# The transposed row maxima move into the score ring's banks, and the filling matmuls leave the attention loop

## The chip, the cores and the metric

One Trainium2 chip, all 8 cores. The metric is the device time of the slowest core in microseconds. Before the change three runs gave 400.1, 400.96 and 401.11 us; the median is 400.96 us.

## The reference

One transformer layer in float32 on x of 4 x 2048 x 256:

```
x = x + attention(layernorm(x))         # 16 heads of 16, causal softmax, then a 256x256 projection
x = x + ffn(layernorm(x))               # ternary weights with a rank-16 addition, relu squared, 1024 hidden
scores = q k^T / 4, masked to the lower triangle;  probs = softmax(scores);  out = probs v
```

## The kernel before, in words

**Who does what.** Two cores share one of the four batch elements and take its 128-row tiles in turn, so a core owns 1024 query rows and sees all 2048 keys. Each core runs on its own: layer norm and the q, k, v projections (`build_qkv`), the attention (`build_attention`), then the feed-forward part (`build_mlp`). q and k go through DRAM and come back as stacks of rows in SBUF (`load_stacks`, one DMA of 128 KB for each of six places of a stack, L708).

**Attention.** The work is cut in 8 tasks (`TASKS`: 4 heads by 512 own queries); the first four, over the first 512 queries, have 5 steps each, the last four 13 steps each, 72 steps in all. A step is 128 keys by 512 queries by 4 heads. It has four banks: TensorE writes the scores of one head into a PSUM bank (`scores`, L1383), ScalarE takes the exponential into SBUF (`exponentials`, L1120). The three banks of `ps_s` form a ring: use n of the ring waits until use n - 3 is taken (semaphore `ring_taken`). Two steps later TensorE multiplies the probabilities with v into `ps_acc` (`values`, L1410).

**Row maxima.** The exponentials need each query's maximum, and that is had by forming the scores once more, the other way round: 144 items, 10 for each of the first four tasks and 26 for each of the last four. An item is two matmuls of 512 columns or more of fewer columns into one of the two slots of `ps_m` (`form_max`, L1362); VectorE reduces it (`reduce_max`, L1161, or L1168 with the causal window added). When all items of a task are reduced, VectorE finds the negated maxima and splits them in a high and a low part (`find_max`, `split_max`, L1180 to L1190). Three items later TensorE transposes them (`turn_max`, L1346), VectorE copies the result from PSUM (`turn_rows`, L1201), and SyncE stores it with two DMAs into the rows of the query stack (`store_rows`, L1034). Thereby the score matmuls subtract the maximum themselves. The transposed maxima occupy a slot of `ps_m` like an item, in the order `SLOT_USES`.

**The order of the work** is written out once (`plan`) and every engine goes through its own part of it in that order. An opening forms items 0 to 27 and turns the rows of tasks 0 and 1. Then come half-steps, two banks each: scores of two banks, mostly one item (two at a few half-steps), and the values of half a step. The rows of task 2 (named rows 2 here, and so on) stand after the second half of step 1, rows 3 after the first half of step 6, rows 4, 5, 6 and 7 after the first half of steps 18, 31, 44 and 57. After item 143 there are no items; the late weights are prepared there instead.

**SyncE's queue.** In the opening it loads stacks, then stores rows 0 and 1, then starts six q loads of the second 512 queries. It waits for rows 2 and stores them, and only then starts the twelve k loads (LOADS 7 and 8, 1.5 MB) which task 4's first item, item 40, waits for (`form_max`, `stack_in`). Item 40 stands in the first half of step 5.

**Filling matmuls.** `fill` (L362) issues matmuls of 128x128 by 512 columns whose result nobody reads. In the opening there are 8 at its start (`FIRST_FILLS`), 2 after each item, 6 ahead of each turned row and 12 at its end (`LAST_FILLS`). In the loop there is one ahead of each bank of steps 0 to 4 (`fills_of`, `FILLED_STEPS`, 20 in all), and four after each of the transposes of rows 2 to 7 (`TURN_FILLS`, 24 in all), which wait for the bank that the next scores use:

```python
if MAX_END[x] >= OPENING:
    bank = next_bank(at)
    pe.wait_ge(ring_taken, bank - BANKS + 1)
    fill(pe, keep["w_o"], ps_s[:, bank % BANKS], TURN_FILLS)
```

Of the kernel before, what the change touches and what calls it, by code (L numbers as in the profile page):

```python
# [9 lines left out]
ACT = mybir.ActivationFunctionType  # L10
AX = mybir.AxisListType

P = 128
# [18 lines left out]
GH = 4  # L32
# [126 lines left out]

SLOT_USES = [event for y in range(NM + ROWS_BEHIND) for event in max_events(y) if event[0] in ("item", "rows")]  # L160


def slot_use(what, x):

    return SLOT_USES.index((what, x))


def acc_piece(s):

    return 1 if s + 1 in TASK_END else 0 if s + 2 in TASK_END else None  # L170
# [42 lines left out]


def banks_taken(s):

    return GH * (s + 1)


def uses_before(k):  # L220

    return k // 2
# [100 lines left out]

WARM_FILLS, FIRST_FILLS, ITEM_FILLS, LAST_FILLS = 18, 8, 2, 12

ROW_FILLS, TURN_FILLS = 6, 4
FILLED_STEPS = 5


def fills_of(s, bank):  # L330

    return 1 if s < FILLED_STEPS else 0


def load_o(sp, scr, dst_o, dst_r, loaded, c):
# [663 lines left out]
def build_attention(nc, io, keep, scr, sh, lead):  # L999

    with ExitStack() as ctx:  # L1001
# [20 lines left out]
        def _(sp):  # L1022

            def store_rows(k):

                u, c = TASKS[k]
                stacks = sh.stacks(u)

                sp.wait_ge(slot_freed, slot_use("rows", k) + 1)
                for r in range(2):  # L1030
                    rows = slice(ROW * r + MARKED, ROW * r + MARKED + MROWS)
                    dst = stacks.q[rows, c, stacks.at(u, 0):stacks.at(u, PAIRS - 1) + 1]
                    src = max_rows[k % 2][r * MROWS * PAIRS * TT:(r + 1) * MROWS * PAIRS * TT]
                    sp.dma_start(dst.rearrange("a p (t q) -> a (p t) q", q=P).bitcast(F32), src.bitcast(F32)).then_inc(rows_in[k % 2], 16)  # L1034
# [69 lines left out]
        def _(act):  # L1104
# [3 lines left out]
            def exponentials(s, bank):  # L1108

                if bank == 0:  # L1110
                    if s >= RING:

                        act.wait_ge(pv_done, s - RING + 1)
                    if s == 0:
                        for n in range(NKC):
                            await_parts(act, sh, n)
                k = GH * s + bank

                act.wait_ge(ring_filled, k + 1)
                act.activation(probs[:, s % RING, bank], ps_s[:, k % BANKS], ACT.Exp).then_inc(ring_taken, 1)  # L1120

# [13 lines left out]
            for what, x in PLAN:  # L1135
                if what == "bank":
                    exponentials(*x)
                elif what == "values" and x[1] == 1 and acc_piece(x[0]) is not None:
                    copy_acc(x[0], acc_piece(x[0]))
                elif x == "split_first":  # L1140
                    copy_high(act, lead.o_t, lead.o_in[0], lead.o_scaled, lead.o_copied, 0)
                elif x == "norm_first":
                    lead.norm.take_root(act, 0)

        @block.vector
        def _(dve):

            def reduce_max(y):

                k, (kind, pieces) = MAXES[y]  # L1150
                use = slot_use("item", y)
                slot, p, t = use % SLOTS, pieces[0][0], pieces[0][1]
# [22 lines left out]
            def find_max(k):  # L1175


                dve.wait_ge(slot_freed, slot_use("item", MAX_END[k] - 1) + 1)
                found = maxes[k % 2][:, :, :, :, 0:SHARERS * (TASKS[k][1] + 1)]
                dve.tensor_reduce(neg_max[k % 2][:], found.rearrange("q r p t i -> q r (p t) i"),  # L1180
                                  AX.X, ALU.max, negate=True).then_inc(max_found, 1)

            def split_max(k):
# [7 lines left out]
                                   ALU.subtract).then_inc(max_parted, 1)  # L1191

            def turn_rows(k):

                use = slot_use("rows", k)

                dve.wait_ge(slot_filled, use + 1)
                if uses_before(k) > 0:

                    dve.wait_ge(rows_in[k % 2], 16 * ROWS * uses_before(k))  # L1200
                dve.tensor_copy(max_rows[k % 2][:], ps_m[0:MAX_ROWS, 2 * (use % SLOTS), 0:P]).then_inc(slot_freed, 1)  # L1201

# [89 lines left out]
            for what, x in PLAN:  # L1292
                if what == "item":
                    reduce_max(x)
                elif what == "found":
                    find_max(x)
                    split_max(x)
                elif what == "rows":
                    turn_rows(x)
                elif what == "invert":  # L1300
# [30 lines left out]
        def _(pe):  # L1331

            def await_slot(use):
# [4 lines left out]
                return use % SLOTS  # L1338

            def turn_max(k):  # L1340


                pe.wait_ge(max_parted, 2 * (k + 1))
                slot = await_slot(slot_use("rows", k))
                parts = max_parts[k % 2][:].bitcast(F32).rearrange("p r a x -> p (r a x)")
                pe.transpose(ps_m[0:MAX_ROWS, 2 * slot, 0:P], parts, keep["ident"][:]).then_inc(slot_filled, 1)  # L1346

            def form_max(y):

                k, (kind, pieces) = MAXES[y]  # L1350
                u, c = TASKS[k]
                stacks, slot = sh.stacks(u), await_slot(slot_use("item", y))
                if y in MAX_START:
# [13 lines left out]
            def scores(s, bank):  # L1367

                k, blocks = STEPS[s]
                u, c = TASKS[k]  # L1370
                stacks, use = sh.stacks(u), GH * s + bank
                if use >= BANKS:

                    pe.wait_ge(ring_taken, use - BANKS + 1)
                if s in TASK_START and bank == 0:

                    pe.wait_ge(rows_in[k % 2], 16 * ROWS * (uses_before(k) + 1))
                if fills_of(s, bank) > 0:
                    fill(pe, keep["w_o"], ps_s[:, use % BANKS], fills_of(s, bank))
                p, r = bank // 2, bank % 2  # L1380
                rows = slice(ROW * r, ROW * r + MARKED + MROWS)
                for j, q0, col, width in blocks:
                    last = pe.matmul(ps_s[:, use % BANKS, col:col + width], stacks.k[rows, stacks.at(u, p), j * P:(j + 1) * P],  # L1383
                                     stacks.q[rows, c, stacks.at(u, p), q0:q0 + width], start=True, stop=True, skip_group_check=True)
                last.then_inc(ring_filled, 1)
# [30 lines left out]
            def turn_low():  # L1416


                pe.wait_ge(slot_freed, len(SLOT_USES))

# [46 lines left out]

            def next_bank(at):

                s, bank = next(x for what, x in PLAN[at:] if what == "bank")  # L1470
                return GH * s + bank

            pe.wait_ge(sh.early_marks, 16 * MARK_LOADS)
            fill(pe, keep["w_o"], ps_acc[:], FIRST_FILLS)
            for at, (what, x) in enumerate(PLAN):
                if what == "bank":
# [5 lines left out]
                elif what == "rows":  # L1482
                    if MAX_END[x] < OPENING:
                        fill(pe, keep["w_o"], ps_acc[:], ROW_FILLS)
                    turn_max(x)
                    if MAX_END[x] >= OPENING:
                        bank = next_bank(at)

                        pe.wait_ge(ring_taken, bank - BANKS + 1)
                        fill(pe, keep["w_o"], ps_s[:, bank % BANKS], TURN_FILLS)  # L1490
                elif what == "values":
# [295 lines left out]
```

## Time and profile before

The profiled execution took 400.7 us, of which its slowest core, core 2, spans 399.0 us; the other 1.7 us lie around the span.

| what | value |
|---|---|
| median of three runs | 400.96 us |
| profiled execution, its slowest span | 400.7 us, 399.0 us |
| spans of the eight cores | 387.5, 392.5, 399.0, 396.9, 389.6, 396.7, 387.4, 397.9 us |
| PE / VectorE / ScalarE / GpSimd busy | 87% / 75% / 51% / 18% |
| mean granted TensorE clock of core 2 | 0.940 of 2.4 GHz |

A half-step in the loop is 1.2 to 1.3 us where nothing is in its way. The matmul durations of the trace overlap, so that a row of matmuls is read by the distance between the starts. The slices of the page are averages over stages with different limits: the opening lies at 67 to 120 us of core 2, the loop with items at 120 to 286, the loop without at 286 to 339, the feed-forward part behind it.

### The profile page before, as it was taken

What the parts mean: (1) busy time and instruction counts of PE and PEld (TensorE: products, weight loads), DVE (VectorE), ACT (ScalarE), POOL (GpSimd) and SP (SyncE); (2) the same over time, 40 slices, a digit from 0 to 9 for tenths busy, and PEclk for the clock granted to TensorE, in tenths of its full rate; (3) what the DMA queues carried; (4) which work ended last, traced back from release to release, by engine and by line L of the source; (5) the groups of instructions that cost most, each with busy time, mean ns of one, the idle gap of its engine ahead of it and who ended that gap; (6) DMA issues with size and microseconds to landing.
All of it is one profiled execution on the core that took longest, in us unless ns stands there. A gap on an engine that the chain in (4) does not pass through costs nothing. (4 is left out here: it accounts for less than half of the span.)

```text
span 399.0 us, 7198 instructions; the slowest of 8 cores (387.4 to 399.0 us)
## 1 busy us (share of the span) xinstructions
PE 347.4 (87%) x2801; PEld 203.0 (51%) x2801; DVE 298.1 (75%) x630; ACT 203.8 (51%) x378; POOL 72.0 (18%) x76
## 2 busy tenths in 40 slices
PE   6059994996599989999999999999999998858995
PEld 2048783453365544545444434444544445648984
DVE  2997981897466478998999899899588765455742
ACT  1014331000004457887987888788885675544370
POOL 5910000000000111111001000100116220172190
PEclk9559997999589999999999999999999999996999
DMA  6559979997150741142220000040048000030101
GB/s 152 129 60 265 164 161 223 177 148 139 33 75 6 106 57 55 29 95 70 58 54 3 2 30 2 24 122 2 3 95 230 21 2 2 28 105 3 53 2 53
DMA packets 23063, 30.30 MB, mean 76 GB/s; under 512 B 6360, under 2 KB 12344, under 8 KB 22868
## 3 DMA queue, kind: packets, MB, share of 16 engines
q1 hardware_dynamic: 21972, 28.78, 34.4%
q10 hardware_dynamic: 1056, 1.05, 1.1%
q8 instruction: 22, 0.36, 0.4%
q14 instruction: 13, 0.11, 0.1%
HBM read 20.01 MB, written 9.62 MB: 74 GB/s over the span
## 5 line engine op out<-in xcount | busy, mean ns | idle before, releaser
L1120 ACT ACTIVATE probs<-ps_s 128x512 f32<-128x512 f32 x288 | 156.8, 596 | 106.9 <-PE ps_s L1383 103.5
L1161 DVE TENSOR_REDUCE maxes<-ps_m 128x2 f32<-128x1024 f32 x80 | 96.8, 1220 | 24.1 <-PE ps_m L1362 23.4
L1410 PE MATMUL ps_acc<-probs,vs 128*32 128x256 f32 (+1 forms) x1280 | 91.5, 368 | 2.3 <-ACT acc_sb L1133 1.9
L1168 DVE CUSTOM_DVE_ANT_0 sums_masked<-ps_m,window 128x512 f32<-128x512 f32 (+1 forms) x128 | 73.4, 620 | 13.2 <-PE ps_m L1362 11.5
L1383 PE MATMUL ps_s<-qs,ks 58*128 58x512 f32 (+3 forms) x384 | 79.5, 413 | 0.0
L1362 PE MATMUL ps_m<-ks,qs 56*128 56x512 f32 (+3 forms) x416 | 68.0, 360 | 9.2 <-issue 7.7
L1092 POOL TENSOR_SCALAR_AFFINE_SELECT probs<-probs 128x512 f32<-128x512 f32 x32 | 21.0, 668 | 275.8 <-ACT probs L1120 275.8
L1383 PEld LDWEIGHTS ps_s<-qs,ks 58*128 58x128 f32 x384 | 36.6, 184 | 54.5 <-ACT probs L1120 41.1
L1362 PEld LDWEIGHTS ps_m<-ks,qs 56*128 56x128 f32 x416 | 38.9, 189 | 22.9 <-issue 12.5
L1410 PEld LDWEIGHTS ps_acc<-probs,vs 128*32 128x32 f32 x1280 | 26.8, 108 | 39.7 <-issue 24.6
L362 PE MATMUL ps_acc<-w_o 128*128 128x512 f32 x86 | 32.0, 487 | 5.7 <-PEq L753 5.7
L1585 POOL TENSOR_TENSOR hid<-square,hid 128x512 fp32r<-128x512 f32 x16 | 24.0, 1522 | 29.1 <-DVE square L1597 23.6
L362 PEld LDWEIGHTS ps_acc<-w_o 128*128 128x128 f32 x86 | 16.5, 220 | 13.5 <-issue 9.6
L362 PE MATMUL ps_s<-w_o 128*128 128x512 f32 x52 | 18.8, 442 | 0.3 <-PEq L1001 0.3
L960 PE MATMUL ps_t<-ident,xn 128*128 128x128 f32 x32 | 5.1, 312 | 15.4 <-DVE xn L508 15.4
L1597 DVE TENSOR_TENSOR square<-relu 128x512 f32<-128x512 f32 x12 | 13.2, 1096 | 5.1 <-ACT relu L1657 4.7
L931 ACT ACTIVATE probs<-ps_qk,b_qk 128x512 fp32r<-128x512 f32 x12 | 8.2, 686 | 10.8 <-PE ps_qk L236 10.8
L1657 ACT ACTIVATE relu<-ps_s 128x512 f32<-128x512 f32 x16 | 9.5, 596 | 7.2 <-PE ps_s L236 5.7
L234 PE MATMUL ps_qk<-xn_t,w_qkv 128*128 128x512 f32 x24 | 10.5, 437 | 2.7 <-DVE xn_t L595 2.7
L234 PE MATMUL ps_s<-mxn_t,w 128*128 128x512 f32 x32 | 12.7, 398 | 0.0
L960 PEld LDWEIGHTS ps_t<-ident,xn 128*128 128x128 f32 x32 | 4.3, 161 | 16.5 <-issue 14.9
L235 PE MATMUL ps_s<-mxn_t,w 128*128 128x512 f32 x32 | 12.6, 395 | 0.0
(139 smaller groups left out, 415.3 us busy)
## 6 DMA issues: line engine op xcount, KB each, us to landing
ks<-k_scr SPq DMA_DIRECT2D x48, 128.0 KB, 6.2
k_scr<-probs SPq DMA_DIRECT2D x8, 512.0 KB, 10.4
qs<-q_scr SPq DMA_DIRECT2D x24, 128.0 KB, 5.0
q_scr<-probs SPq DMA_DIRECT2D x4, 512.0 KB, 4.9
o_scr<-acc_sb SPq DMA_DIRECT2D x8, 256.0 KB, 2.4
ks<-k_marks_scr SPq DMA_DIRECT2D x4, 320.0 KB
x<-in_x SPq DMA_DIRECT2D x2, 512.0 KB, 7.5
x<-in_x ACTq DMA_DIRECT2D x2, 512.0 KB, 5.1
```

Of the source, the lines that this page charges most:

```text
L234: pe.matmul(out, sh, mh, start=start, stop=False)
L235: pe.matmul(out, sh, ml, start=False, stop=False)
L362: pe.matmul(bank, w_o[:, 0, 0, 0:P], w_o[:, 0].rearrange("p k d -> p (k d)"), start=True, stop=True, skip_group_check=True)
L1092: pool.affine_select(out=tile, in_=tile, compare_op=ALU.is_ge, fill=0.0, base=0, pattern=[[0, GH], [1, P]], channel_multiplier=-1).then_in ...
L1120: act.activation(probs[:, s % RING, bank], ps_s[:, k % BANKS], ACT.Exp).then_inc(ring_taken, 1)
L1161: last = dve.tensor_reduce(most[:, :, p, t, spot], ps_m[:, 2 * slot:2 * slot + 2], AX.X, ALU.max)
L1168: last = dve.tensor_tensor_reduce(sums_masked[:, use % SLOTS, r, 0:width], ps_m[:, 2 * slot + r, 0:width], window[:, windowed(t):windowed( ...
L1362: last = pe.matmul(ps_m[:, 2 * slot + r, col:col + width], stacks.q[rows, c, stacks.at(u, p), tt * P:(tt + 1) * P], stacks.k[rows, stacks. ...
L1383: last = pe.matmul(ps_s[:, use % BANKS, col:col + width], stacks.k[rows, stacks.at(u, p), j * P:(j + 1) * P], stacks.q[rows, c, stacks.at( ...
L1410: last = pe.matmul(ps_acc[h * VW:(h + 1) * VW, q0 + a - col:q0 + b - col], vs[:, j, GH * u + h], probs[:, s % RING, h, a:b], start=(s in T ...
L1585: pool.tensor_tensor(hid[:, 1, m], square[:, m], hid[:, 0, m].bitcast(F32), ALU.subtract).then_inc(low_done, 1)
L1597: dve.tensor_tensor(square[:, m], relu[:, m], relu[:, m], ALU.mult).then_inc(dve_squared, 1)
```

## The change

The rows leave the slots of `ps_m` and take a use of the score ring. The ring's uses are numbered in the plan's order over banks and rows together (`RING_USES`, 288 + 8 uses). TensorE transposes into the ring's next bank. ScalarE, no longer VectorE, copies the 32x128 result out, in plan order between its exponentials, and SyncE waits for that copy. The items number their slots by themselves. All 44 filling matmuls of the loop go, with the wait ahead of the four; `LAST_FILLS` goes from 12 to 16.

```diff
+RING_USES = {event: i for i, event in enumerate(event for event in plan() if event[0] in ("bank", "rows"))}
 def banks_taken(s):
-    return GH * (s + 1)
+    return RING_USES["bank", (s, GH - 1)] + 1
...
-WARM_FILLS, FIRST_FILLS, ITEM_FILLS, LAST_FILLS = 18, 8, 2, 12
-ROW_FILLS, TURN_FILLS = 6, 4
-FILLED_STEPS = 5
+WARM_FILLS, FIRST_FILLS, ITEM_FILLS, LAST_FILLS = 18, 8, 2, 16
+ROW_FILLS = 6
...
 # SyncE, store_rows
-                sp.wait_ge(slot_freed, slot_use("rows", k) + 1)
+                sp.wait_ge(ring_taken, RING_USES["rows", k] + 1)
...
 # ScalarE
+            def take_rows(k):
+                use = RING_USES["rows", k]
+                act.wait_ge(ring_filled, use + 1)
+                if uses_before(k) > 0:
+                    act.wait_ge(rows_in[k % 2], 16 * ROWS * uses_before(k))
+                act.copy(max_rows[k % 2][:], ps_s[0:MAX_ROWS, use % BANKS, 0:P]).then_inc(ring_taken, 1)
...
 # VectorE
-            def turn_rows(k):
-                use = slot_use("rows", k)
-                dve.wait_ge(slot_filled, use + 1)
-                if uses_before(k) > 0:
-                    dve.wait_ge(rows_in[k % 2], 16 * ROWS * uses_before(k))
-                dve.tensor_copy(max_rows[k % 2][:], ps_m[0:MAX_ROWS, 2 * (use % SLOTS), 0:P]).then_inc(slot_freed, 1)
...
 # TensorE
+            def await_bank(use):
+                if use >= BANKS:
+                    pe.wait_ge(ring_taken, use - BANKS + 1)
+                return use % BANKS
...
-                slot = await_slot(slot_use("rows", k))
+                bank = await_bank(RING_USES["rows", k])
-                pe.transpose(ps_m[0:MAX_ROWS, 2 * slot, 0:P], parts, keep["ident"][:]).then_inc(slot_filled, 1)
+                pe.transpose(ps_s[0:MAX_ROWS, bank, 0:P], parts, keep["ident"][:]).then_inc(ring_filled, 1)
...
-                if fills_of(s, bank) > 0:
-                    fill(pe, keep["w_o"], ps_s[:, use % BANKS], fills_of(s, bank))
...
-                    if MAX_END[x] >= OPENING:
-                        bank = next_bank(at)
-                        pe.wait_ge(ring_taken, bank - BANKS + 1)
-                        fill(pe, keep["w_o"], ps_s[:, bank % BANKS], TURN_FILLS)
```

## Rows read from the trace of the kernel before

**Rows 1.** Spans and clock of the cores: the slowest core.

```profile
core 2: 399.0 us, clock 0.940
```

**Rows 2.** Windows of core 2: window, length, busy us (x) of PE, PEld, DVE, ACT, POOL, clock, DMA, GB/s.

```profile
120.00:145.00 25.00, 25.00 (x163) 13.67 (x161) 14.45 (x43) 11.96 (x20) 2.36 (x4) 1.00 0.49 66
186.00:218.00 32.00, 31.42 (x344) 14.07 (x336) 31.34 (x57) 27.96 (x54) 2.29 (x4) 1.00 0.18 44
287.00:300.00 13.00, 12.67 (x138) 5.98 (x141) 8.95 (x21) 10.27 (x22) 2.61 (x4) 1.00 0.39 93
```

**Rows 3.** Groups by line on ScalarE: busy us, mean ns, idle before, releasers.

```profile
L1120 ACT ACTIVATE probs<-ps_s 128x512 f32<-128x512 f32 x288 | 156.8, 596 | 106.9 <-PE ps_s L1383 103.5
L1133 ACT COPY acc_sb<-ps_acc 128x256 f32<-128x256 f32 x16 | 6.1, 378 | 1.3 <-PE ps_acc L1410 1.3
```

**Rows 4.** Timeline of TensorE, opening's end and two half-steps with fills: start, length.

```profile
117.22 3.02 PE L362 MATMUL ps_acc<-w_o 128*128 128x512 f32 x12
...
136.93 0.50 PE L362 MATMUL ps_s<-w_o 128*128 128x512 f32 x1
...
139.50 0.49 PE L362 MATMUL ps_s<-w_o 128*128 128x512 f32 x1
```

**Rows 5.** Timeline of TensorE, scores of successive half-steps without fills.

```profile
153.93 0.51 PE L1383 MATMUL ps_s<-qs,ks 58*128 58x384 f32 x4
...
155.22 0.50 PE L1383 MATMUL ps_s<-qs,ks 58*128 58x384 f32 x4
```

**Rows 6.** Timeline of VectorE from item 28 to rows 2.

```profile
122.03 0.69 DVE L1168 CUSTOM_DVE_ANT_0 sums_masked<-ps_m,window 128x512 f32<-128x512 f32 x1 [3.02 <-PE ps_m L1362]
...
124.55 1.22 DVE L1161 TENSOR_REDUCE maxes<-ps_m 128x2 f32<-128x1024 f32 x1
...
126.10 0.17 DVE L1190 TENSOR_TENSOR max_parts<-neg_max,max_parts 128x16 fp32r<-128x16 f32 x1
...
128.27 0.69 DVE L1168 CUSTOM_DVE_ANT_0 sums_masked<-ps_m,window 128x512 f32<-128x512 f32 x1 [0.64 <-PE ps_m L1362]
```

**Rows 7.** Timeline around SyncE's queue and item 40.

```profile
129.80 1.27 SPq L1034 DMA_DIRECT2D qs<-max_rows  x2
131.12 6.16 SPq L708 DMA_DIRECT2D ks<-k_scr  x12
...
146.08 0.49 PE L1362 MATMUL ps_m<-ks,qs 56*128 56x512 f32 x2 [0.64 <-DMA ks<-k_scr]
...
152.57 0.50 PE L1383 MATMUL ps_s<-qs,ks 58*128 58x384 f32 x4
```

**Rows 8.** Windows of core 2 around idle TensorE and the k loads, columns as in Rows 2.

```profile
96.00:99.00 3.00, 0.05 (x1) 0.00 (x0) 1.25 (x5) 0.00 (x0) 0.00 (x0) 0.98 0.68 153
103.70:112.00 8.30, 8.25 (x21) 4.72 (x21) 4.29 (x12) 0.00 (x0) 0.00 (x0) 0.50 0.01 2
133.00:145.00 12.00, 12.00 (x101) 6.80 (x100) 6.15 (x17) 5.62 (x10) 1.72 (x3) 1.00 0.95 121
360.80:365.00 4.20, 4.18 (x19) 4.18 (x20) 1.11 (x3) 2.50 (x5) 2.57 (x2) 0.50 0.02 4
```

**Rows 9.** Timeline around rows 6, step 44 (rows 3 to 5 repeat it).

```profile
251.16 0.51 PE L1383 MATMUL ps_s<-qs,ks 58*128 58x384 f32 x4
...
251.76 1.09 ACT L1120 ACTIVATE probs<-ps_s 128x512 f32<-128x512 f32 x2 [0.27 <-PE ps_s L1383]
...
252.46 0.27 PE L1346 MATMUL ps_m<-ident,max_parts 128*32 128x128 f32 x1 [0.51 <-DVE maxes L1161]
...
252.48 1.17 PE L362 MATMUL ps_s<-w_o 128*128 128x512 f32 x4
...
253.36 0.27 DVE L1201 CAST max_rows<-ps_m 32x128 fp32r<-32x128 f32 x1
...
254.15 0.30 PEld L1383 LDWEIGHTS ps_s<-qs,ks 58*128 58x128 f32 x4 [0.41 <-issue]
...
254.98 1.23 DVE L1161 TENSOR_REDUCE maxes<-ps_m 128x2 f32<-128x1024 f32 x1 [1.35 <-PE ps_m L1362]
```

**Rows 10.** Timeline around rows 7: scores of steps 57 (first half) and 57 (second half).

```profile
285.41 0.50 PE L1383 MATMUL ps_s<-qs,ks 58*128 58x384 f32 x4
...
287.57 0.50 PE L1383 MATMUL ps_s<-qs,ks 58*128 58x384 f32 x4
```

More of the change, by code:

```diff
@@ L156, in max_events @@
     return got
-SLOT_USES = [event for y in range(NM + ROWS_BEHIND) for event in max_events(y) if event[0] in ("item", "rows")]
-def slot_use(what, x):
-    return SLOT_USES.index((what, x))
 def acc_piece(s):
@@ L319, in take_banks @@
         self.ps_acc = t.ps("ps_acc", [P, CH])
-WARM_FILLS, FIRST_FILLS, ITEM_FILLS, LAST_FILLS = 18, 8, 2, 12
-ROW_FILLS, TURN_FILLS = 6, 4
-FILLED_STEPS = 5
-def fills_of(s, bank):
-    return 1 if s < FILLED_STEPS else 0
+WARM_FILLS, FIRST_FILLS, ITEM_FILLS, LAST_FILLS = 18, 8, 2, 16
+ROW_FILLS = 6
 def load_o(sp, scr, dst_o, dst_r, loaded, c):
@@ L1116, in exponentials @@
                             await_parts(act, sh, n)
-                k = GH * s + bank
-                act.wait_ge(ring_filled, k + 1)
-                act.activation(probs[:, s % RING, bank], ps_s[:, k % BANKS], ACT.Exp).then_inc(ring_taken, 1)
+                use = RING_USES["bank", (s, bank)]
+                act.wait_ge(ring_filled, use + 1)
+                act.activation(probs[:, s % RING, bank], ps_s[:, use % BANKS], ACT.Exp).then_inc(ring_taken, 1)
+            def take_rows(k):
+                use = RING_USES["rows", k]
+                act.wait_ge(ring_filled, use + 1)
+                if uses_before(k) > 0:
+                    act.wait_ge(rows_in[k % 2], 16 * ROWS * uses_before(k))
+                act.copy(max_rows[k % 2][:], ps_s[0:MAX_ROWS, use % BANKS, 0:P]).then_inc(ring_taken, 1)
             def copy_acc(s, piece):
@@ L1137, in _ @@
                     exponentials(*x)
+                elif what == "rows":
+                    take_rows(x)
                 elif what == "values" and x[1] == 1 and acc_piece(x[0]) is not None:
@@ L1150, in reduce_max @@
                 k, (kind, pieces) = MAXES[y]
-                use = slot_use("item", y)
+                use = y
                 slot, p, t = use % SLOTS, pieces[0][0], pieces[0][1]
@@ L1175, in find_max @@
             def find_max(k):
-                dve.wait_ge(slot_freed, slot_use("item", MAX_END[k] - 1) + 1)
+                dve.wait_ge(slot_freed, MAX_END[k])
                 found = maxes[k % 2][:, :, :, :, 0:SHARERS * (TASKS[k][1] + 1)]
@@ L1297, in _ @@
                     split_max(x)
-                elif what == "rows":
-                    turn_rows(x)
                 elif what == "invert":
@@ L1351, in form_max @@
                 u, c = TASKS[k]
-                stacks, slot = sh.stacks(u), await_slot(slot_use("item", y))
+                stacks, slot = sh.stacks(u), await_slot(y)
                 if y in MAX_START:
@@ L1370, in scores @@
                 u, c = TASKS[k]
-                stacks, use = sh.stacks(u), GH * s + bank
-                if use >= BANKS:
-                    pe.wait_ge(ring_taken, use - BANKS + 1)
+                stacks, place = sh.stacks(u), await_bank(RING_USES["bank", (s, bank)])
                 if s in TASK_START and bank == 0:
                     pe.wait_ge(rows_in[k % 2], 16 * ROWS * (uses_before(k) + 1))
-                if fills_of(s, bank) > 0:
-                    fill(pe, keep["w_o"], ps_s[:, use % BANKS], fills_of(s, bank))
                 p, r = bank // 2, bank % 2
@@ L1382, in scores @@
                 for j, q0, col, width in blocks:
-                    last = pe.matmul(ps_s[:, use % BANKS, col:col + width], stacks.k[rows, stacks.at(u, p), j * P:(j + 1) * P],
+                    last = pe.matmul(ps_s[:, place, col:col + width], stacks.k[rows, stacks.at(u, p), j * P:(j + 1) * P],
                                      stacks.q[rows, c, stacks.at(u, p), q0:q0 + width], start=True, stop=True, skip_group_check=True)
@@ L1416, in turn_low @@
             def turn_low():
-                pe.wait_ge(slot_freed, len(SLOT_USES))
+                pe.wait_ge(slot_freed, NM)
                 pe.wait_ge(late.low_in, 16 * 4)
@@ L1466, in turn_scales @@
                 last.then_inc(late.s_ready, 1)
-            def next_bank(at):
-                s, bank = next(x for what, x in PLAN[at:] if what == "bank")
-                return GH * s + bank
             pe.wait_ge(sh.early_marks, 16 * MARK_LOADS)
             fill(pe, keep["w_o"], ps_acc[:], FIRST_FILLS)
-            for at, (what, x) in enumerate(PLAN):
+            for what, x in PLAN:
                 if what == "bank":
```

## The prediction

> **What bounds the kernel now.** I read the spans of the cores first: core 2 ends last [rows 1], so everything below is its timeline. Then the windows by stage [rows 2]. In 120 to 145 us, steps 0 to 4 with their fills, TensorE is never idle while VectorE is busy 14.45 of 25 us: TensorE bounds, and a good part of what it does is filling. In 186 to 218 us, a stretch with no turned rows, VectorE is busy 31.34 of 32 us: there VectorE bounds. Behind item 143 VectorE has room and TensorE and ScalarE hand banks to each other. The timelines then give the distances: a half-step with fills takes 139.50 - 136.93 = 2.57 us [rows 4], one of the same steps' kind without them 155.22 - 153.93 = 1.29 us [rows 5]. Last, SyncE's queue with the landing of its loads [rows 7], since a faster stage asks for its data earlier.
>
> **End of the opening.** The four added fills stand in TensorE's stream with nothing beside them: 12 take 3.02 us [rows 4], about 0.24 each with the last one's latency, so +0.9 us until the first scores. The two fills that stood ahead of the first two banks go. A filled half-step holds two of them and is 1.28 us longer than one without (2.57 against 1.29) [rows 4, 5], so they were worth 0.9 to 1.3 us, and item 28 is formed when it was before, and VectorE starts on it at about 122.0 as now [rows 6]. Net 0.
>
> **Steps 0 to 4, up to item 40.** Without fills VectorE sets the pace. From 122.03 to the split at 126.10 it already runs without a gap [rows 6]; the first gap, 0.64 us, is before item 32 and goes. Rows 2 can be transposed once the split is done (126.3) and item 32 is formed (its slot is free at 125.7, when the reduction that starts at 124.55 ends). The copy on ScalarE stands behind two exponentials and ends at about 127.1, where SyncE now goes on at 129.80 [rows 7]. Gain there 2.7 us. The rest of the stage would be faster still: 12 items of 1.22 us [rows 6] and 0.64 for the find and split are 15.4 us, so that TensorE stands before item 40 at about 136.4, against 146.08 now. But item 40 needs the twelve k loads, which SyncE starts only behind rows 2. Now it runs 146.08 - 129.80 = 16.3 us after rows 2, and the last 0.64 us of that TensorE already waits for the DMA; the DMA engines are 95% busy from 133 to 145 [rows 7, 8]. Nothing makes the loads shorter. So item 40 comes at 127.1 + 16.3 = 143.4: the stage gains 2.7 us and not 9.7, and TensorE stands idle for about 7 us.
>
> **The clock.** The row for an idle TensorE is the opening's: it idles from 96 us on, and the granted clock leaves 1.00 before 99 (0.98 mean over 96 to 99); after work starts again at 103.7 it stays at 0.50, the 1.2 GHz level, for 8.3 us, TensorE being busy throughout; in the feed-forward part it stays low 4.2 us [rows 8]. Here a wait of 7 us follows steps that had no fills, so I take the drop as likely. A half-step has 4 matmuls of 512 columns and values worth one more (eight of 256 columns, the four heads side by side): 5 x 512 / 1.2 GHz = 2.1 us, with gaps 2.3, against 1.29 at full clock: +1.0 each. Over 8.3 us that is 3.6 half-steps, +3.6 us; over 4.2 us +1.8; with no drop 0. I take 3.6, as that row is the nearest: a DMA wait, then items. VectorE has no room to make it good later [rows 2].
>
> **The turned rows.** In the half-step of rows 6 the scores of one half to the next take 254.15 - 251.16 = 2.99 us instead of 1.29 [rows 9, 5]. The parts: TensorE waits 0.51 for a slot that VectorE frees, issues four fills, and VectorE, behind its copy, idles 1.35 until item 121. Rows 3 to 5 look the same. After the change TensorE needs only a bank three uses back, which ScalarE has long taken, and VectorE goes from item 120 at 253.4 to item 121 as soon as that is formed. The copy's price on ScalarE: 596 ns for 512 columns and 378 for 256 [rows 3] give 0.27 for 128, the same as VectorE's copy [rows 9]. It delays the next exponentials by 0.3 us. Bounds for a turned row's gain: 1.7 (the whole excess) and 0 (the copy and the ring give all of it back); VectorE's chain, which bounds here, gives 254.98 - 253.4 less 0.3 for forming item 121, so 1.3 us. Rows 3 to 6: 4 x 1.3 = 5.2. Rows 7 has no items behind it: 287.57 - 285.41 = 2.16 us [rows 10] for a half-step that should take 1.1 and 0.3 for the copy: 0.8 (bounds 0 and 1.1).
>
> **Edits at nothing.** Rows 0 and 1 leave VectorE while TensorE with its fills paces the opening, or a DMA wait does. The new waits: behind ScalarE's wait for the transpose stand only exponentials whose scores are formed after it; the wait on `rows_in` is for a DMA of a task ago; SyncE's and GpSimd's waits count the same events. On SyncE only rows 2 has something urgent behind it.
>
> **Sum.** -2.7 - 5.2 - 0.8 = -8.7, +3.6 for the clock: -5.1 us on the profiled execution of 400.7, giving 395.6. The median stands 0.26 above that execution, so 395.9 us. The feed-forward part moves forward as a whole; cores up to 2 us behind core 2 gain alike.
>
> **Rivals.** (1) No clock drop, or hardly one: 400.96 - 8.7 = 392.3. For it: the clock holds 1.00 from 287 to 300 us with no items between the scores [rows 2]. Against: no TensorE idle of 7 us is in those rows. 14%. (2) The loads do not bind, and all of the fills' time returns: 9.7 in place of 2.7 and no idle: 400.96 - 15.7 = 385.3. Against it the 0.64 us DMA wait and the 95% [rows 7, 8]. 4%. (3) The ring gives back most of the turned rows' gain: ScalarE's copy stands between the banks, and a row saves 0.6 instead of 1.3: 2.7 + 3.0 - 3.6 = 2.1, 398.9; if all of it goes, about 402, which is no change. ScalarE has 4 of 32 us free [rows 2], which speaks against it. 12%. (4) Slower: the clock, once lost before item 40, stays at 1.2 GHz or falls again and again, because the loop without fills has gaps. Each 2.3 us at the low level costs 1.0. The gains of 8.7 are used up after 20 us, and past 23 us the kernel is slower by over 0.3%; 30 us would give 13 - 8.7 = +4.3, 405.3. For it: both returns seen were in dense stretches. Against it: a cold half-step of 2.1 us of columns in 2.3 is as dense as the opening's. 8%.
>
> The granted clock is 1.00 in 186 to 218 us, with no fill in it and banks changing every 0.6 us [rows 2]. The Trainium skill (TensorE: Matmul & The Clock Gate, section on psum-queue depth-cycling) says that a kernel which cycles through PSUM banks can leave small idle gaps often enough for the clock to oscillate. By that rule the whole loop would go as in rival 4; by the row it doesn't.
>
> **How the numbers follow.** The forecast has 62%. Its own range is 393.5 (a low clock of 4 us) to 398.5 (a turned row saves less, the tail's clock falls at another moment). The range for 8 in 10 takes in rival 1 and the milder form of rival 3: 391.8 to 399.4. A measurement can tell 0.3%, 1.2 us. Faster: 62 + 14 + 4, and 4 of rival 3's 12 for its mild form, make 84%; the other 8 of rival 3 are no change; slower is rival 4, 8%.
>
> **What would show it.** Right: SyncE's rows 2 about 2.7 us earlier relative to item 28; a TensorE wait of about 7 us for `ks` before item 40; the clock at 0.5 for 4 to 9 us behind it, with half-steps of 2.3 us; half-steps with rows at 1.6 us; VectorE near 99% from 160 to 280. Wrong: a clock of 1.00 all through (rival 1), item 40 without a DMA wait (rival 2), 2.5 us or more at each turned row (rival 3), clock below 1.00 past 170 us (rival 4).

## The result and the profile after

| | before | after |
|---|---|---|
| median, 8 runs each on one chip | 401.28 us | 396.5 us |
| ratio, 95% interval | | 0.988 [0.9849, 0.9911] |
| profiled execution, its slowest span | 400.7, 399.0 us (core 2) | 399.0, 397.2 us (core 7) |
| mean of the eight spans | 393.4 us | 387.7 us |
| mean granted clock of the cores | 0.940 to 0.957 | 0.905 to 0.924 |

The kernel is 1.2% faster. In some executions the cores of a die, or one core, show a lower clock and the time is longer; the medians here and below take in all executions, the ratios leave these out. The forecast was 395.9 us, in a range of 391.8 to 399.4. The cores start their attention at different moments, up to 12 us apart, and not in the same order from one execution to the next. So in what follows a core is measured from its own **first scores** (the first scores matmul of step 0). "Last values" is the start of the last matmul with v.

```
us, all eight cores unless said           before           after
first scores, in the span                 108.9 to 120.4   110.6 to 122.4
first scores -> rows 2 on SyncE           9.4              5.7 to 6.0
rows 2 -> rows 3, on SyncE                21.0 to 21.5     18.4 to 22.4
rows 3 -> rows 4                          33.7             32.3 to 33.7
rows 4 -> rows 5 / rows 5 -> rows 6       34.58 / 34.57    33.32 / 33.3
rows 6 -> rows 7                          32.8             33.0
first scores -> last values               218.4 to 218.9   207.8 to 212.3 on seven (mean 210.5), core 7 219.3
first scores -> end                       277.6 to 280.6   269.7 to 273.5 on seven, core 7 278.1
low clock in the first 42 us of these     none             14 to 24 us on every core
```

Core 7 is the slowest. The spans:

```profile
core 2: 384.0 us, clock 0.924
...
core 7: 397.2 us, clock 0.905
```

First core 7's windows (columns as in [rows 2]; its first scores are at 119.1):

```profile
119.00:124.00 5.00, 3.67 (x25) 2.13 (x26) 4.06 (x13) 3.86 (x8) 0.64 (x1) 0.97 0.00 0
124.00:133.00 9.00, 9.00 (x59) 4.77 (x57) 6.42 (x19) 4.15 (x9) 1.22 (x2) 0.50 0.63 89
133.00:138.00 5.00, 4.69 (x58) 2.41 (x56) 4.45 (x15) 3.13 (x7) 0.63 (x1) 0.91 1.06 131
138.00:142.00 4.00, 0.94 (x6) 0.52 (x10) 0.82 (x4) 0.97 (x2) 0.00 (x0) 0.84 0.30 38
142.00:147.00 5.00, 5.00 (x41) 1.90 (x33) 3.56 (x6) 2.61 (x6) 0.64 (x1) 0.50 0.01 3
195.00:228.00 33.00, 32.89 (x357) 14.98 (x357) 32.00 (x56) 28.44 (x56) 2.49 (x4) 1.00 0.10 23
292.00:295.00 3.00, 2.58 (x18) 1.53 (x10) 3.00 (x10) 0.69 (x2) 0.00 (x0) 0.89 0.71 205
295.00:311.00 16.00, 16.00 (x68) 6.95 (x70) 6.33 (x14) 5.32 (x11) 6.20 (x6) 0.50 0.25 80
```

The clock is already at its lower level 5 us behind the first scores, long before item 40. It comes back at 133 to 138, falls again in the wait for the k loads (TensorE 0.94 us busy of 4.00), and holds 1.00 in the long dense part. It is low once more from 295 to 311, while the late weights are prepared. That last stretch is on this core alone: it reached its last values 8.8 us behind the mean of the other seven (219.3 against 210.5). The wait for the loads, and how a cold half-step looks, on core 7's TensorE timeline:

```profile
115.23 3.93 PE L349 MATMUL ps_acc<-w_o 128*128 128x512 f32 x16
...
124.71 0.80 PE L1372 MATMUL ps_s<-qs,ks 58*128 58x384 f32 x4
...
127.16 0.80 PE L1372 MATMUL ps_s<-qs,ks 58*128 58x384 f32 x4
...
137.35 0.50 PE L1372 MATMUL ps_s<-qs,ks 58*128 58x512 f32 x2
...
141.06 0.80 PE L1356 MATMUL ps_m<-ks,qs 56*128 56x512 f32 x2 [3.21 <-DMA ks<-k_scr]
```

A cold half-step is 127.16 - 124.71 = 2.45 us. TensorE waits 3.21 us for `ks`, the longest such wait of any core; the others have 0 to 2.4. The 16 last fills take 3.93 us where 12 took 3.02 [rows 4].

Six cores, core 2 among them, have one fall and at most 1.4 us of waiting for the loads. Core 2 is the mildest of the eight: its clock is low for 13.6 us, the least of all, and its wait is 0.70 us.

```profile
114.30:118.00 3.70, 2.76 (x21) 1.73 (x22) 2.91 (x10) 2.85 (x6) 0.64 (x1) 1.00 0.00 0
119.00:132.00 13.00, 13.00 (x87) 6.74 (x89) 9.22 (x28) 6.27 (x13) 1.22 (x2) 0.50 0.60 117
132.00:140.00 8.00, 7.29 (x89) 3.69 (x89) 7.14 (x16) 5.80 (x13) 1.27 (x2) 0.99 0.11 15
190.00:235.00 45.00, 44.89 (x481) 20.45 (x481) 43.83 (x79) 38.85 (x74) 3.12 (x5) 1.00 0.04 11
```

```profile
134.65 0.49 PE L1356 MATMUL ps_m<-ks,qs 56*128 56x512 f32 x2 [0.70 <-DMA ks<-k_scr]
```

In the first 3.70 us, the half-steps that have scores and items but no values yet, TensorE is busy 2.76 us. Then the clock falls. It stays at 0.50 for 13 us of uninterrupted work. From 140 us on it is 1.00, and VectorE is busy 43.83 of 45.00 us, 97% where the prediction expected near 99% between 160 and 280.

Rows 6 on core 2, to be laid beside [rows 9]:

```profile
235.85 0.50 PE L1372 MATMUL ps_s<-qs,ks 58*128 58x384 f32 x4
...
236.44 1.09 ACT L1107 ACTIVATE probs<-ps_s 128x512 f32<-128x512 f32 x2 [0.27 <-PE ps_s L1372]
236.56 0.28 PE L1340 MATMUL ps_s<-ident,max_parts 128*32 128x128 f32 x1
237.35 0.68 PE L1372 MATMUL ps_s<-qs,ks 58*128 58x384 f32 x3
237.41 0.24 ACT L1117 CAST max_rows<-ps_s 32x128 fp32r<-32x128 f32 x1
...
238.41 1.23 DVE L1160 TENSOR_REDUCE maxes<-ps_m 128x2 f32<-128x1024 f32 x1 [0.28 <-PE ps_m L1356]
...
238.87 0.51 PE L1372 MATMUL ps_s<-qs,ks 58*128 58x256 f32 x4
```

Scores to scores is 237.35 - 235.85 = 1.50 us where it was 2.99; TensorE has no wait ahead of the transpose, ScalarE's copy takes 0.24 us, and VectorE idles 0.28 us where it idled 1.35. The half-step behind it takes 238.87 - 237.35 = 1.52 us, and before it took 255.44 - 254.15 = 1.29:

```profile
255.44 0.51 PE L1383 MATMUL ps_s<-qs,ks 58*128 58x256 f32 x4
```

So the two half-steps together went from 4.28 to 3.02 us, which is 1.26 less. Rows 7 on the same core, beside [rows 10]:

```profile
268.84 0.50 PE L1372 MATMUL ps_s<-qs,ks 58*128 58x384 f32 x4
...
270.17 0.91 PE L1372 MATMUL ps_s<-qs,ks 58*128 58x384 f32 x4
...
271.57 0.50 PE L1372 MATMUL ps_s<-qs,ks 58*128 58x256 f32 x4
```

The copy delays the second half-step too, so both count: 271.57 - 268.84 = 2.73 us. Before, the same two half-steps took 3.16 (the 2.16 of [rows 10] and 1.00 for the next).

### The profile page after: what moved, and what is told of

It is laid out like the page before. It is cut to its first block and busy times, and to the rows that moved or that the text cites. A ratio compares the mean times of both kernels' runs of the same rounds, so it can differ in the third digit from the quotient of the medians.

```text
span 397.2 us, 7116 instructions; the slowest of 8 cores (382.2 to 397.2 us)
## 1 busy us (share of the span) xinstructions
PE 344.9 (87%) x2761; PEld 200.0 (50%) x2761; DVE 296.1 (75%) x622; ACT 204.4 (51%) x386; POOL 70.7 (18%) x76
## 5 line engine op out<-in xcount | busy, mean ns | idle before, releaser
L1399 PE MATMUL ps_acc<-probs,vs 128*32 128x256 f32 (+1 forms) x1280 | 96.5, 386 | 2.3 <-ACT acc_sb L1130 1.9
L1372 PE MATMUL ps_s<-qs,ks 58*128 58x512 f32 (+3 forms) x384 | 78.6, 430 | 0.0
L349 PE MATMUL ps_acc<-w_o 128*128 128x512 f32 x90 | 33.0, 483 | 5.9 <-PEq L740 5.9
L349 PEld LDWEIGHTS ps_acc<-w_o 128*128 128x128 f32 x90 | 17.3, 220 | 13.8 <-issue 9.8
L1117 ACT CAST max_rows<-ps_s 32x128 fp32r<-32x128 f32 x8 | 2.0, 248 | 41.5 <-PE ps_s L1340 41.5
L495 DVE TENSOR_SCALAR xn<-x,mv_attn,rstd_attn 128x256 f32<-128x256 f32 x16 | 15.2, 1014 | 0.3
L229 PE MATMUL ps_s<-mxn_t,w 128*128 128x512 f32 x32 | 12.7, 398 | 0.0
```

Source lines behind the costliest of these rows:

```text
L229: pe.matmul(out, sh, mh, start=start, stop=False)
L349: pe.matmul(bank, w_o[:, 0, 0, 0:P], w_o[:, 0].rearrange("p k d -> p (k d)"), start=True, stop=True, skip_group_check=True)
L495: last = eng.tensor_scalar(xn[:, t], x[:, t], self.mv[:, t, 0:1], self.rstd[:, t:t + 1], ALU.subtract, ALU.mult)
L1372: last = pe.matmul(ps_s[:, place, col:col + width], stacks.k[rows, stacks.at(u, p), j * P:(j + 1) * P], stacks.q[rows, c, stacks.at(u, p), ...
L1399: last = pe.matmul(ps_acc[h * VW:(h + 1) * VW, q0 + a - col:q0 + b - col], vs[:, j, GH * u + h], probs[:, s % RING, h, a:b], start=(s in T ...
```

## The experiments

"Changed" is the kernel after the change. Ratios are to the kernel before, run on the same chip, with 95% intervals. The median of the kernel before on that chip stands behind "before". "Last values" is the mean over the cores of the distance from the first scores, in the one profiled execution of each kernel; before it was 218.6, changed 210.5 (seven cores).

### The step fills and the turn fills, each by itself

Changed, with one fill ahead of each bank of steps 0 to 4 again:

```diff
+FILLED_STEPS = 5
...
+                if s < FILLED_STEPS:
+                    fill(pe, keep["w_o"], ps_s[:, place], 1)
```

> The changed kernel with one fill ahead of each bank of steps 0 to 4 again. My theory: the fills of these steps only fill the time until the k loads land and hold the clock. Expected: granted clock 1.00 on every core for the 30 us behind the first scores, where the changed kernel loses it on all eight after 3.5 to 6 us; rows 2 on SyncE's queue 8.5 us or more behind the first scores (changed kernel 5.7 to 6.0); last values 212 to 214 us behind the first scores (changed kernel 208 to 212), so the time 1 to 3 us above the changed kernel's. Rival, the lost clock costs more than the fills: last values earlier than in the changed kernel, below 209 us, and the time below its.

Measured: 397.59 us (before 402.87), 0.9836 [0.9781, 0.9892]; last values 211.8 (211.2 to 213.3), rows 2 8.4 us behind the first scores, rows 3 to 4 32.3 to 32.6. No core loses the clock in the 42 us behind its first scores; core 2, from its first scores on:

```profile
120.80:145.00 24.20, 24.09 (x157) 13.06 (x156) 14.82 (x44) 12.18 (x22) 2.50 (x4) 1.00 0.48 67
```

The 20 fills do hold the clock, and they cost about what they save: 1.3 us more to the last values than without them. In the run times the two can't be told apart, as the intervals overlap. Rows 3, here outside any cold stretch, save 33.7 - 32.3 = 1.4 us.

Changed, with four fills behind each transpose of rows 2 to 7 again, into the ring's next bank:

```diff
+                    if MAX_END[x] >= OPENING:
+                        use = next(RING_USES[event] for event in PLAN[at:] if event[0] == "bank")
+                        fill(pe, keep["w_o"], ps_s[:, await_bank(use)], 4)
```

> The changed kernel with four fills behind each transpose of rows 2 to 7 again, rows still in the ring. My theory: of the 1.3 us that a turned row saves, the four fills are about 0.9 (4 x 0.22 us in TensorE's stream, where VectorE waits for the item behind them) and the slot shared with VectorE the rest. Expected: the distance from one task's rows to the next's on SyncE's queue 34.0 to 34.3 us (changed 33.3, before 34.6), the time 3 to 5 us above the changed kernel's. Rival, the stall was VectorE's slot and the fills stood in time that was lost anyway: 33.3 to 33.5 us, and the time within 1 us of the changed kernel's.

Measured: 403.36 us (before 402.87), 0.9973 [0.993, 1.0015]; last values 217.5. SyncE's stores of rows 4, 5 and 6 on core 2:

```profile
174.96 1.45 SPq L1021 DMA_DIRECT2D qs<-max_rows  x2
...
209.50 1.39 SPq L1021 DMA_DIRECT2D qs<-max_rows  x2
...
244.01 1.34 SPq L1021 DMA_DIRECT2D qs<-max_rows  x2
```

34.54 and 34.51 us, nearly the 34.58 and 34.57 of before the change, where the changed kernel has 33.3: the fills cost 1.2 us for each turned row, more than expected, and 7.0 us to the last values. With them in the ring nearly the whole gain is gone (217.5 against 218.6). No other single edit of the study changes the last values by more.

The kernel before, without the wait and the four fills of each turned row (the rows still go through `ps_m` and VectorE):

```diff
-                    if MAX_END[x] >= OPENING:
-                        bank = next_bank(at)
-                        pe.wait_ge(ring_taken, bank - BANKS + 1)
-                        fill(pe, keep["w_o"], ps_s[:, bank % BANKS], TURN_FILLS)
```

> The kernel before without the four fills behind the transposes of rows 2 to 7 and the wait ahead of them; rows still in a slot of ps_m, copied by VectorE. My theory: this alone gives most of a turned row's gain: the distance from one task's rows to the next's 33.6 to 33.8 us (before 34.6, changed 33.3), the time 4 us below the kernel before. Rival, the shared slot is the cost: 34.3 us or more, the time within 1.5 us of the kernel before.

Measured: 401.84 us (before 402.87), 0.991 [0.9861, 0.9959]; last values 213.5. Its stores of rows 4 to 6 on core 2:

```profile
181.72 1.45 SPq L1034 DMA_DIRECT2D qs<-max_rows  x2
...
215.39 1.39 SPq L1034 DMA_DIRECT2D qs<-max_rows  x2
...
249.01 1.34 SPq L1034 DMA_DIRECT2D qs<-max_rows  x2
```

33.67 and 33.62 us. The changed kernel has 33.34 and 33.30 there:

```profile
171.04 1.45 SPq L1021 DMA_DIRECT2D qs<-max_rows  x2
...
204.38 1.40 SPq L1021 DMA_DIRECT2D qs<-max_rows  x2
```

So of the 1.26 us that a turned row saves, 0.92 come from taking the fills out and 0.34 from the ring and ScalarE, if the fills go first. Taken in the other order it is 0.06 for the ring (34.58 to 34.52, the run above) and 1.20 for the fills; the two are not independent. At rows 7 the ring and ScalarE's copy cost time: from the first exponential of step 57 to that of step 58 it is 3.17 us before, 2.24 without the four fills, and 2.74 in the changed kernel. On cores 1 and 6 the clock fell for 3.4 us behind a wait of 1.1 us for the loads ahead of item 40.

The kernel before, with `FILLED_STEPS` 5 set to 0:

> The kernel before without the fills of steps 0 to 4; the turned rows as before, with their four fills. My theory: the loads bound this stretch. Expected: the clock falls 4 to 6 us behind the first scores on every core, rows 2 at 6.5 to 8 us behind them (before 9.4), rows 3 20 to 22.5 us behind rows 2, last values 216 to 219 us behind the first scores (before 218.4 to 218.9): the time within 2 us of the kernel before. Rival, the fills were in the way: last values at 212 us or less.

Measured: 401.88 us (before 402.99), 0.9978 [0.9944, 1.0013]: no change. Rows 2 come 1.7 us earlier (7.7 behind the first scores), and the last values are at 216.2 to 219.8 (mean 217.3, before 218.6). The clock falls there too. Core 4, from its first scores:

```profile
122.70:127.00 4.30, 3.24 (x23) 1.78 (x22) 3.50 (x10) 3.23 (x7) 0.64 (x1) 1.00 0.06 6
127.00:137.00 10.00, 8.36 (x49) 5.01 (x49) 6.03 (x22) 3.43 (x7) 1.22 (x2) 0.55 0.38 66
```

The fall needs neither the ring nor a wait for the k loads. Taking the fills out of the first steps is enough, in either kernel.

### The k loads and the clock

In the plan, 18 loads (the six q loads and the twelve k loads) are due two at a half-step, so that the store of rows 2 stands in SyncE's queue behind the six q loads and ahead of the twelve k loads. Here six are due at a half-step, and all 18 stand ahead of rows 2:

```diff
-    **{("load", 6 + i // 6, i % 6): i // 2 for i in range(18)},
+    **{("load", 6 + i // 6, i % 6): i // 6 for i in range(18)},
```

> The changed kernel with SyncE starting all 18 loads of task 4 ahead of rows 2 (the twelve k loads no longer stand behind rows 2). My theory: item 40 waits for these loads, and they take 16 us from rows 2 on. Expected: no wait for ks before item 40 on any core; the clock still falls 4 to 6 us behind the first scores, because TensorE has little to do in the first half-steps; no second fall at item 40; last values 205 to 208 us behind the first scores instead of 208 to 212, the time 2 to 4 us below the changed kernel's. Rival, the cold clock alone sets the pace up to item 40: the same as the changed kernel within 1 us.

Measured: 395.59 us (before 402.87), 0.9809 [0.9761, 0.9857]; last values 207.8, no wait for `ks` on any core. SyncE's queue and two windows of core 5:

```profile
106.71 2.79 SPq L695 DMA_DIRECT2D qs<-q_scr  x6
109.54 5.56 SPq L695 DMA_DIRECT2D ks<-k_scr  x12
...
119.81 1.27 SPq L1021 DMA_DIRECT2D qs<-max_rows  x2
```

```profile
118.00:128.00 10.00, 9.62 (x63) 5.21 (x67) 7.07 (x22) 5.13 (x11) 1.22 (x2) 0.52 0.68 88
128.00:160.00 32.00, 31.64 (x378) 16.18 (x379) 31.51 (x62) 25.98 (x52) 5.45 (x9) 0.99 0.20 48
```

On that core the k loads start 10.3 us ahead of rows 2 rather than behind them; the q loads were ahead already. The clock falls as in the changed kernel. The place of the loads is worth 210.5 - 207.8 = 2.7 us to the last values; in the run times the two intervals still touch.

The early loads, and one fill per bank in steps 0 and 1 alone (8 fills):

```diff
+FILLED_STEPS = 2
...
+                if s < FILLED_STEPS:
+                    fill(pe, keep["w_o"], ps_s[:, place], 1)
```

> The changed kernel with the twelve k loads ahead of rows 2, as in the run with early loads, and one fill ahead of each bank of steps 0 and 1 (8 fills). My theory: the clock falls in those first half-steps, where no values are multiplied yet, and with early loads nothing behind them makes TensorE idle. Expected: granted clock 1.00 on every core for the 40 us behind the first scores, last values 203 to 206 us behind the first scores (changed 208 to 212, early loads alone 205.4 to 209.7), the time 1.5 to 4 us below the run with early loads alone. Rival, the thin stretch is longer than steps 0 and 1 (VectorE paces it with or without values): the clock falls all the same, some us later, and the last values stay at 205 us or more.

Measured: 389.86 us (before 402.99), 0.9665 [0.9595, 0.9735]; last values 203.9 to 204.1 on seven cores and 211.1 on core 2. Core 1, which kept the clock, then core 2, which lost it:

```profile
121.00:136.00 15.00, 15.00 (x114) 7.99 (x112) 12.23 (x36) 9.95 (x19) 1.86 (x3) 1.00 0.63 94
136.00:160.00 24.00, 23.75 (x283) 12.27 (x279) 23.81 (x47) 20.11 (x40) 3.92 (x7) 1.00 0.14 36
```

```profile
116.00:121.00 5.00, 5.00 (x23) 2.52 (x21) 3.01 (x10) 2.39 (x4) 0.23 (x1) 1.00 1.10 141
121.00:137.50 16.50, 16.50 (x92) 8.34 (x91) 9.47 (x27) 7.88 (x15) 1.63 (x3) 0.51 0.33 44
```

With the loads out of the way, the 8 fills gain 207.8 - 204.0 = 3.8 us net on the cores that keep the clock. They put rows 2 back from 5.9 to 8.4 us, a cost of 2.5, and shorten the way from rows 2 to rows 3 from 18.9 to 12.7 us. The price of the clock with the fills held equal is core 2 against the other seven: 211.1 - 204.0 = 7.1 us for 17 us at the low clock, 0.42 us for each.

On core 2 the clock fell although TensorE had been busy for 5.00 of 5.00 us in the window ahead, with the same instructions as on the seven other cores. So a lack of work in the first half-steps is not the whole of what makes it fall.

The same kernel once more, to see whether the clock holds:

> The kernel of the run with early loads and 8 fills in steps 0 and 1, unchanged, in five rounds, for the size of its gain and for how often a core still loses the clock (one of eight did). Expected: 0.965 to 0.975 of the kernel before; last values 204 us behind the first scores on a core that keeps the clock and 210 to 212 on one that loses it, none to two of eight losing it. Rival, the first result was luck: three or more cores lose the clock and the ratio is 0.98 or more.

Measured: 389.04 us (before 401.24), 0.9639 [0.958, 0.9698]; last values 203.9 to 205.9, the clock held through the first steps on all eight cores. (Core 3, with the 205.9, lost it later, for 3.4 us at 167 us behind its first scores.)

The 8 fills without the early loads:

> The changed kernel with one fill ahead of each bank of steps 0 and 1, the k loads where they were. This makes the case that my prediction described: full clock up to item 40, then a wait for the loads. Theory of the prediction: TensorE idles 3 to 7 us before item 40, the clock falls there and stays low 6 to 9 us, rows 3 comes 21 to 22 us behind rows 2, last values 209 to 212 us behind the first scores: no better than the changed kernel. Rival, the loads land as early as TensorE comes: no wait for ks, last values at 206 us or less.

Measured: 399.82 us (before 402.99), 0.9912 [0.988, 0.9944]; last values 214.2 (213.2 to 215.6). Core 1's scores and item 40, and its windows:

```profile
138.10 0.50 PE L1375 MATMUL ps_s<-qs,ks 58*128 58x512 f32 x2
...
146.30 0.79 PE L1357 MATMUL ps_m<-ks,qs 56*128 56x512 f32 x2 [7.70 <-DMA ks<-k_scr]
```

```profile
121.00:137.00 16.00, 15.84 (x124) 8.54 (x122) 13.19 (x40) 10.75 (x20) 1.86 (x3) 1.00 0.26 43
141.00:152.00 11.00, 5.70 (x39) 2.41 (x43) 3.44 (x6) 2.38 (x5) 0.63 (x1) 0.54 0.35 41
```

This is the course that the prediction had described: full clock up to the wait, a wait of 6.1 to 8.8 us at item 40 on all eight cores, and a low clock for 7 to 14 us that begins in it. The last values come later than the 209 to 212 expected, 3.7 us behind those of the changed kernel, which loses its clock early. Of these, 2.5 are not the clock's: the fills put rows 2 back (8.4 against 5.9 us), and with them the k loads and item 40. The loss behind the wait is read from item 40 to the first exponential of step 10: 16.54 us on the mean of the cores, where the run with 20 fills, which keeps its clock, takes 14.15. That is 2.4 us, for 6.3 us of low clock behind item 40 on the mean.

### The end of the opening, and the best version

Changed, with `LAST_FILLS` 12 in place of 16:

> The changed kernel with 12 fills at the end of the opening again, not 16. My theory: the four fills only push the first scores back. Expected: the clock still falls 4 to 6 us behind the first scores, last values 208 to 212 us behind them as with 16, the time 0.5 to 1.5 us below the changed kernel's, which a measurement hardly tells from none. Rival, they hold the clock: it falls at least 1 us sooner relative to the first scores and the last values come 1 us or more later behind them.

Measured: 396.47 us (before 402.99), 0.9845 [0.9783, 0.9908]; last values 211.0. No difference that the runs can tell; the clock falls in the first steps as with 16.

Early loads with fills in steps 0 to 2 (12 fills):

> Early loads and one fill ahead of each bank of steps 0 to 2 (12 fills). If the clock is lost because the stretch up to step 2 is thin, four more fills make it safe: no core loses it in the 40 us behind the first scores; last values 204 to 206 us behind them (VectorE paces this stretch, so that most of a fill's 0.22 us is hidden); the time within 1.5 us of the version with 8 fills. Rival, the fills stand on the path: 2 us more on every core (4 x 0.43).

Measured: 390.67 us (before 401.24), 0.9699 [0.9643, 0.9756]; last values 206.1 to 206.6, clock held on eight of eight: about 2 us more than with 8 fills, as the rival had it.

Early loads, fills in steps 0 and 1, and 12 last fills:

> Early loads, 8 fills in steps 0 and 1, and 12 fills at the end of the opening, not 16. With 16 they cost 0.9 us on TensorE's path ahead of the first scores. Expected: the first half-steps keep the clock as with 16 (none to two cores of eight lose it), the time 0 to 1.5 us below the version with 16. Rival, fewer fills lose the clock more often: three or more cores, and a time 2 us or more above.

Measured: 387.1 us (before 401.24), 0.9617 [0.9568, 0.9667]; last values 203.9 to 204.5, clock held on eight of eight. It is the fastest of the study and beats both kernels, the changed one by 2.7% (0.9617 / 0.988, worked out from the two ratios, which are from different chips). From the same kernel with 16 last fills (0.9639) it can't be told.

## Why the prediction came out near, point by point

**Turned rows: right.** Rows 4 and 5 save 34.58 - 33.32 = 1.26 us each and rows 3 about 1.4, against 1.3 in the prediction. At rows 6 on core 2 it is 1.49 in the half-step itself, less 0.23 in the next. The cause was left as one number there; the runs split it, 0.92 to 1.20 for the fills and 0.34 to 0.06 for the ring and the copy, by the order in which they are taken. Rival 3 (the ring gives the gain back, a row saves 0.6) is refuted for rows 3 to 6 by the 1.26; it holds for rows 7 alone, where the ring and the copy take 0.5 us of the 0.93 that the fills give.

**Rows 7: mis-sized.** 3.16 - 2.73 = 0.43 us where the term said 0.8. The half-step itself went from 2.16 to 1.33 us, as the term has it, but the copy delays the one behind it as well (1.40 instead of 1.00), which the prediction did not count.

**Rows 2: right.** They come 3.5 us earlier relative to the first scores; less the 0.9 of the four more last fills that is 2.6, against 2.7.

**The loads behind rows 2: right as a mechanism, not as a wait of 7 us.** The wait appears in full only where TensorE arrives at full clock: 6.1 to 8.8 us on every core with 8 fills. In the changed kernel it was 0 to 3.2. What holds is the distance: item 40 stood 15.7 to 16.3 us behind rows 2 before, and 14.3 to 16.4 in the changed kernel, the 16.3 of the prediction. (Twelve items of 1.22 and 0.64 make 15.3 us and not the 15.4 written there; nothing else moves with it.)

**The clock: this is the step that failed.** The prediction said that TensorE runs at full clock up to item 40, stands idle for 7 us, and is then at the low level for 8.3 us, for +3.6 us. The clock fell on all eight cores 3.5 to 6 us behind the first scores, in work, and stayed low for 14 to 24 us in all. It did not cost more for that, but less. Rows 2 (3.5) and rows 3 to 7 (5.6) make 9.1 us, and the last values came 8.1 us earlier, which leaves 1.0 us net for the cold time on the mean of seven cores. A TensorE that is slow ahead of item 40 mostly spends the time in which it would have waited for the loads, as item 40 comes hardly later behind rows 2 than before (16.4 us at most, against 16.3). What is left of the cold time behind item 40 does cost: from item 40 to the first exponential of step 10 it is 14.0 us on core 2, whose clock was back, and 14.8 to 17.4 on the others.

The price of the term was near where nothing covers it: 3.6 us for 8.3 us is 0.43 us for each us of low clock, and the one core that lost its clock with early loads and 8 fills paid 0.42. In the very case that the term describes (8 fills, loads in place) the loss behind item 40 was 2.4 us and not 3.6. And the row that it was taken from belongs to a longer low stretch: in the opening of the kernel before, the clock is at 0.50 from 98.9 to 112.5 us, 13.6 us, of which the 8.3 counted are a part (core 2, columns as in [rows 2]):

```profile
98.90:103.70 4.80, 0.00 (x0) 0.00 (x0) 0.00 (x0) 0.00 (x0) 0.00 (x0) 0.50 0.32 91
103.70:112.50 8.80, 8.75 (x23) 5.08 (x25) 4.54 (x13) 0.00 (x0) 0.00 (x0) 0.50 0.01 2
```

**Rival 4** said that the kernel would be slower once the clock is low for over 23 us. The low stretches reached 24 us, and the gain stayed, for that same reason. Its sign, a clock below 1.00 past 170 us, came in the attention of core 7 alone. Its ground against itself, that a cold half-step is as dense as the opening's and so would be short, fell too: 13.00 us busy of 13.00 at 0.50. **Rival 1**, no fall, is refuted on eight of eight cores. **Rival 2**, the loads don't bind, is refuted by the early loads: 2.7 us.

**The sum agrees with less than it seems.** The forecast was -5.1 us and the medians differ by 4.8, but misses with opposite signs lie in it, so that the nearness is partly luck. The last values came 8.1 us earlier relative to the first scores on seven cores, where the forecast's own terms make 6.0 (5.1, and the 0.9 by which the first scores are later). The mean of the first scores did move by 0.95 (114.32 to 115.27 us), but it lies at 115.3 to 118.4 in the eight executions with 16 last fills, so that the opening varies by more than this term from one to the next. And the slowest core of the profiled execution was one that lost its clock again at 295 us, at a price of about 8 us. Over all eight cores the mean span fell by 5.7 us: 0.95 more to the first scores, 7.0 less from there to the last values, 0.3 more behind.

The prediction had let the part behind item 143 keep its clock. Such a late fall is seen in three other runs too, for 3.4 us on one core each (core 4 with the 20 step fills, core 0 with 12 last fills, core 3 of the repeated run with early loads). These four are among 80 cores without the four fills of rows 7; of the 24 cores with them (before, step fills out, turn fills in the ring) none had one. That is too few to say that these fills had prevented it.

From before to after, in last values: 218.6; without the turn fills 213.5 (-5.1); rows through the ring, with the step fills, 211.8 (-1.7, of which up to 0.9 is that the four more last fills make the first scores later while VectorE goes on, and the rest is some 0.3 us gained at each of rows 3 to 6 and 0.5 lost at rows 7); without the step fills 210.5 (-1.3, with a clock loss in it).

## What to carry to other kernels

Fills in a loop are worth what they protect, less their own time: here 24 of them behind transposes guarded a clock that the dense loop held by itself, and cost 5 to 7 us, while 8 in the first steps earned 3.8 us net, and only once the transfer that bound there had been moved. So find the stretch where the clock falls, and fill that one alone. When a stage is made faster, look first at what it waits for next: moving twelve loads ahead of one wait in a queue, an edit of one line, was worth as much as two of the six turned rows, and made the fills of the first steps pay. A low clock cost little here while it ran beside a transfer that bound, and 0.42 us for each us where nothing covered it.

## What the runs showed of the hardware

The granted clock fell to its lower level, 1.2 GHz, while TensorE was working: on core 2 of the changed kernel after 3.70 us in which it was busy 2.76. The prediction had expected an idle time of microseconds ahead of a fall. In the four half-steps without values TensorE has gaps of 0.4 to 0.6 us ahead of the items (core 7), and the clock fell on all eight cores. The Trainium skill (TensorE: Matmul & The Clock Gate, section on psum-queue depth-cycling) describes a kernel whose micro-idles between groups of matmuls are frequent enough for the clock to oscillate. The trace agrees with it for these half-steps. It does not agree for the rest of the loop, which cycles through the same banks and keeps 1.00 (44.89 us busy of 45.00), and small gaps do not explain core 2 of the run with early loads and 8 fills, where the clock fell behind 5.00 us busy of 5.00. The runs show that fills in the first steps hold the clock on nearly every core; what sets the fall off stays open.

Once low, the clock stayed low through uninterrupted work for longer than in the rows of before: 13.00 us of 13.00 busy on core 2, 16.50 of 16.50 in one experiment, where [rows 8] have 8.3 and 4.2 us of work. On core 5 of the changed kernel it is at 0.50 for 23.9 us, TensorE busy 23.19 of them. Why one stretch lasts 10 us and another 24 was not found.

Eight fills of 512 columns, one ahead of each bank of the first two steps, held the clock on 23 of 24 cores (three executions with early loads), and twelve on eight of eight. So even the filled version is not sure: one core that loses the clock is 7 us late, and the kernel's time is that of its slowest core.
